# A two-router transformer block: weight halves through PSUM, fewer attention loads, and matmuls without reader

## The edit

In the first router PE multiplies the high half of each weight block by an identity matrix into PSUM (four matmuls of 512 columns), and DVE subtracts from that copy, one step later than before, where it read the high half in SBUF. In the second router PE executes matmuls whose result nothing reads: 40 before the first transposes and 8 before the transposes of every group. PE's waits at the start of a router move to the first use of what is waited for. In attention SP loads the global keys and values only when a new batch begins (and otherwise raises the semaphores by what those loads would have given), and the two pad rows come in one DMA; its loop over the spans is written out by batch.

```diff
+STIR_FIRST, STIR = 40, 8
...
+        psW = m.ps("psW", [P, 4, FFN // 2])
...
-            pe.wait_ge(wr_in, 16)
-            pe.wait_ge(ordered, ORDER_LINKS)
             if first_time:
                 pe.wait_ge(const_set, CONST_LINKS)
-            else:
-                pe.wait_ge(start, 4)
-                pe.wait_ge(wout_lo, 1)
...
             def project(g):
+                if g == 0:
+                    pe.wait_ge(start, 4)
+                    pe.wait_ge(wout_lo, 1)
                 pe.wait_ge(at_lo, g + 1)
...
+            def stir(out, times):
+
+                for _ in range(times):
+                    pe.matmul(out, c["w1"][:, 0, 0, 0:P], c["w1"][:, 0, 0, 0:GTOK], start=True, stop=True)
+
             def turn(g):
-                pe.wait_ge(xn_ready, g + 1)
                 if g > 0:
                     pe.wait_ge(kept0, g)
                     pe.wait_ge(kept1, g)
+                if not first_time:
+                    stir(psT[0][:, :], STIR)
+                pe.wait_ge(xn_ready, g + 1)
...
             def score(g):
+                if g == 0:
+                    pe.wait_ge(wr_in, 16)
...
             def places(g):
...
+                if g == 0:
+                    pe.wait_ge(ordered, ORDER_LINKS)
...
+            def copy_high(n):
+
+                pe.wait_ge(w_hi, n + 1)
+                if n > 0:
+                    pe.wait_ge(w_lo, n)
+                for q in range(4):
+                    ins = pe.matmul(psW[:, q, :], c["ident16"][:, :],
+                                    w_parts[n % 2][:, n // 2, 0, q * FFN // 2:(q + 1) * FFN // 2], start=True, stop=True)
+                ins.then_inc(w_copied, 1)
+
             def step(g):
+                if not first_time and g == -4:
+                    stir(psA[0][:, :], STIR_FIRST)
...
+                if first_time and exists(g + 2):
+                    copy_high(g + 2)
...
             def weights_low(n):
-                dve.wait_ge(w_hi, n + 1)
-                dve.scalar_tensor_tensor(w_parts[n % 2][:, n // 2, 1, :], w32[n % W_BUFS][:, :], W_FFN,
-                                         w_parts[n % 2][:, n // 2, 0, :],
-                                         ALU.mult, ALU.subtract).then_inc(w_lo, 1)
+                dve.wait_ge(w_copied, n + 1)
+                dve.scalar_tensor_tensor(w_parts[n % 2][:, n // 2, 1, :].rearrange("p (q n) -> p q n", q=4),
+                                         w32[n % W_BUFS][:, :].rearrange("p (q n) -> p q n", q=4), W_FFN,
+                                         psW[:, :, :], ALU.mult, ALU.subtract).then_inc(w_lo, 1)
...
-                if first_time and exists(g + 2):
-                    weights_low(g + 2)
+                if first_time and exists(g + 1):
+                    weights_low(g + 1)
...
-            def load_keys(i, b):
+            def load_keys(i, b, new_batch=True):
...
-                        sp.dma_start(k[b][rows, :, SPAN_K:SPAN_K + N_GLOBAL],
-                                     ks[a][of, :, bass.ds(global_keys, N_GLOBAL)]).then_inc(k_in[b], 16)
+                        if new_batch:
+                            sp.dma_start(k[b][rows, :, SPAN_K:SPAN_K + N_GLOBAL],
+                                         ks[a][of, :, bass.ds(global_keys, N_GLOBAL)]).then_inc(k_in[b], 16)
                         n += 2
...
+                sp.dma_start(k[b][PARTS * HD:P:QT, :, 0:SPAN_K],
+                             scratch["padk"][0:1, bass.ds(at, SPAN_K)].unsqueeze(1).to_broadcast(
+                                 [2, PAIRS, SPAN_K])).then_inc(k_in[b], 16)
+                n += 1
+                if not new_batch:
+                    sp.sem_inc(k_in[b], 16 * 2 * 3)
...
+            with sp.Fori(0, BATCH - 1) as j:
+                for n in range(TURNS_B):
+                    turn_over(j * TURNS_B + n, n == TURNS_B - 1)
+            for n in range(TURNS_B - 1):
+                turn_over((BATCH - 1) * TURNS_B + n, False)
```

More of the change, by code:

```diff
@@ L239, in router_phase @@
         w32 = [m.sb(f"w32_{k}", [P, 2 * FFN]) for k in range(W_BUFS)]
-        w_in, w_hi, w_lo = each("w_in", W_BUFS), m.sem("w_hi"), m.sem("w_lo")
+        w_in, w_hi, w_lo, w_copied = each("w_in", W_BUFS), m.sem("w_hi"), m.sem("w_lo"), m.sem("w_copied")
+        psW = m.ps("psW", [P, 4, FFN // 2])
         w_parts = (c["w1"], c["w2"])
@@ L1514, in attention_phase @@
     TURNS = SPANS // 2
+    TURNS_B = TURNS // BATCH
     AHEAD = 10
@@ L1554, in attention_phase @@
     taken, added = both("taken"), both("added")
-    Q_LOADS, K_LOADS, V_LOADS = 2 * 2 * TILES_S, 2 * (3 * 2 + 1), 2 + 2 * 2
+    Q_LOADS, K_LOADS, V_LOADS = 2 * 2 * TILES_S, 2 * 3 * 2 + 1, 2 + 2 * 2
     def duo(i, s):
@@ L1679, in load_queries, with load_values @@
                                          ).then_inc(q_in[b], 16)
-            def load_values(i, b):
+            def load_values(i, b, new_batch=True):
                 tok, first, _, global_keys = places(i, b)
@@ L1693, in load_values @@
                                  ).then_inc(v_in[b], 16)
-                    sp.dma_start(vg[b][rows, cols], vs[bass.ds(global_keys, N_GLOBAL), cols]).then_inc(v_in[b], 16)
+                    if new_batch:
+                        sp.dma_start(vg[b][rows, cols], vs[bass.ds(global_keys, N_GLOBAL), cols]
+                                     ).then_inc(v_in[b], 16)
+                if not new_batch:
+                    sp.sem_inc(v_in[b], 16 * 2)
             def load_gate(i, b):
@@ L1722, in _, with turn_over @@
                 load_gate(0, b)
-            with sp.Fori(0, TURNS - 1) as i:
+            def turn_over(i, new_batch):
                 for b in two:
@@ L1727, in _ @@
                     sp.nop(nofuse=True)
-                    load_keys(i + 1, b)
+                    load_keys(i + 1, b, new_batch)
                     load_queries(i + 1, b)
@@ L1731, in _ @@
                     sp.nop(nofuse=True)
-                    load_values(i + 1, b)
+                    load_values(i + 1, b, new_batch)
                     store(i, b)
                     load_gate(i + 1, b)
+            with sp.Fori(0, BATCH - 1) as j:
[3 more added lines that the diff above has]
+                turn_over((BATCH - 1) * TURNS_B + n, False)
             for b in two:
```

## The computation

```python
# x: (4, 2048, 256) float32, 8192 tokens
def ffn(x):                                   # mixture of experts, 8 experts, 2 per token
    probs = softmax(x @ Wr)
    topk_probs, topk_experts = top_k(probs, 2)
    for e in range(8):                        # gated sum, at most 2560 tokens per expert
        y = y.at[idx].add(g[:, None] * (relu(x[idx] @ W1[e]) @ W2[e]))   # 256 -> 1024 -> 256
    return y

def attention(x):                             # 16 heads of 16
    q, k, v = split(x @ Wqkv + bqkv)
    local  = softmax(q k^T / 4 where |i - j| <= 64) v
    global = softmax(q k[first 64]^T / 4) v[first 64]
    gate   = sigmoid(x @ Wg + bg)
    return ((1 - gate) * local + gate * global) @ Wout + bout

x = x + 0.5 * ffn(layernorm(x))
x = x + attention(layernorm(x))
x = x + 0.5 * ffn(layernorm(x))
```

## Where the time went without the edit

| | |
|---|---|
| median of 3 runs | 3130.72 us |
| profiled execution | 3131.81 us, span 3130.0 us |
| busy share of the span | PE 83%, DVE 55%, ACT 50%, POOL 52% |
| first router, 140 to 160 us | of 20 us: POOL busy 16.03, DVE 13.10, ACT 8.45, PE 6.87; DMA share 0.43 |
| attention, 1260 to 2060 us | of 800 us: DVE busy 758.47, ACT 653.33, PE 650.54, POOL 507.10; granted clock 0.96; DMA share 0.40 |
| second router, 2180 to 2200 us | of 20 us: PE busy 16.71, DVE 13.12, POOL 10.93, ACT 5.46; granted clock 0.66 |
| expert layers, both phases | 6528 matmuls of 128x256 f16 in the first product (L1042): mean 274 ns |
| granted clock, second router, in steps of 20 us from 2100 us | 0.59, 0.87, 0.90, 0.59, 0.66, 0.76, 0.64, 0.70, 0.67, 0.84 |

### Profiler output for the unedited kernel

One profiled execution on the slowest core, in us unless ns is written; L12 is line 12 of the kernel. 1 busy time (PEld: TensorE's weight loads), 2 busy tenths in 40 slices (PEclk: granted clock), 3 DMA queues, 4 the chain that ended last, 5 costly groups with the idle time before them and its releaser, 6 DMA issues. The chain is left out here.

```text
span 3130.0 us, 87280 instructions
## 1 busy us (share of the span) xinstructions
PE 2601.5 (83%) x27048; PEld 2252.9 (72%) x27049; DVE 1709.4 (55%) x4938; ACT 1566.1 (50%) x3496; POOL 1634.6 (52%) x1804
## 2 busy tenths in 40 slices
PE   4429999999995783888888888858857999999998
PEld 4428999999995452777777777746546999999997
DVE  7752333333332783999999999946663333333332
ACT  4314444444442563888788888833213444444443
POOL 6874444444443342666666666634673444444444
PEclk9999999999998897999999999977758999999999
DMA  8412333333333684344444344424412333333332
GB/s 274 169 39 43 49 48 49 49 48 49 49 48 61 163 205 111 75 93 92 93 92 93 92 93 92 92 83 156 163 63 36 51 48 48 49 49 48 51 48 46
DMA packets 455351, 258.22 MB, mean 82 GB/s; under 512 B 273624, under 2 KB 432985, under 8 KB 455003
## 3 DMA queue, kind: packets, MB, share of 16 engines
q1 hardware_dynamic: 394458, 184.16, 23.2%
q0 software_dynamic: 60800, 72.93, 14.1%
HBM read 166.33 MB, written 98.97 MB: 85 GB/s over the span
## 5 line engine op out<-in xcount | busy, mean ns | idle before, releaser
L1136 DVE SCALAR_TENSOR_TENSOR ffn_hT<-ffn_psH,ffn_hT 128x512 f16<-128x512 f32 x544 | 376.2, 692 | 1012.3 <-ACT ffn_hT L1098 1012.3
L1042 PE MATMUL ffn_psH<-ffn_xT,const_w 128*128 128x256 f16 x6528 | 739.8, 274 | 2.6 <-DVE ffn_xT L1129 1.6
L1056 PE MATMUL ffn_psY<-const_w,ffn_hT 128*128 x6528 | 734.9, 273 | 0.0
L1042 PEld LDWEIGHTS ffn_psH<-ffn_xT,const_w 128*128 x6528 | 640.8, 98 | 79.7 <-issue 3.4
L1056 PEld LDWEIGHTS ffn_psY<-const_w,ffn_hT 128*128 128x128 f16 x6528 | 638.8, 98 | 72.3
L1098 ACT ACTIVATE ffn_hT<-ffn_psH 128x512 f16<-128x512 f32 x544 | 324.9, 597 | 237.6 <-PE ffn_psH L1042 237.6
L1109 ACT ACTIVATE ffn_y<-ffn_psY,ffn_entry 128x256 f32<-128x256 f32 x272 | 114.2, 471 | 625.2 <-PE ffn_psY L1056 619.8
L1836 ACT ACTIVATE att_prob<-att_psS,att_shift 128x192 f32<-128x192 f32 x1024 | 347.6, 424 | 124.8 <-DVE att_probG L1892 124.5
L1772 PE MATMUL att_psT<-const_ident,att_prob 128*128 128x128 f32 x1536 | 277.7, 292 | 124.5 <-DVE att_probT L1899 122.2
L414 POOL DMA_INDIRECT scratch_list<-route_entry,route_slot_i x256 | 267.0, 1043 | 119.9 <-issue 80.6
L1620 POOL CAST att_probT<-att_prob 128x512 f16<-128x512 f32 x256 | 156.0, 609 | 308.2 <-ACT att_prob L1827 308.2
(11 more groups left out here) (182 smaller groups left out, 4347.6 us busy)
## 6 DMA issues: line engine op xcount, KB each, us to landing
att_k<-scratch_ks SPq DMA_DIRECT2D x192, 96.0 KB
route_w<-in_L_ffn_W SPq DMA_DIRECT2D x16, 1024.0 KB, 6.4
att_v<-scratch_vs SPq DMA_DIRECT2D x32, 408.0 KB, 3.3
scratch_vs<-qkv_vrow SPq DMA_DIRECT2D x16, 544.0 KB, 4.7
att_v<-scratch_vs SPq DMA_DIRECT2D x32, 272.0 KB, 3.7
att_v<-scratch_vs SPq DMA_DIRECT2D x64, 136.0 KB, 3.4
route_x<-in_L_attn_hidden_states SPq DMA_DIRECT2D x16, 512.0 KB, 7.3
scratch_acc<-in_L_attn_hidden_states SPq DMA_DIRECT2D x16, 512.0 KB, 8.0
```

Of the source, the lines that this page charges most:

```text
L1042: ins = pe.matmul(psH[f2][:, f * SLOTS:(f + 1) * SLOTS], w1[:, wh, k * FFN + col:k * FFN + col + P], xT[b][xh][:, k, :], start=(k == 0 and ...
L1056: ins = pe.matmul(psY[b][:, h * D:(h + 1) * D], hT[b][hh][:, f, h * P:(h + 1) * P], w2[:, wh, f * D:(f + 1) * D], start=(f == 0 and (wh, h ...
L1136: dve.scalar_tensor_tensor(hT[b][1][:, 2 * f2:2 * f2 + 2, :].rearrange("p f n -> p (f n)"), psH[f2][:, :], 0.0, hT[b][0][:, 2 * f2:2 * f2 ...
```

## Expected

The prediction took POOL's sends to bound the first router, DVE attention and PE the second router. Gains of 20, 3 and 10 us sum to 33: 3130.7 - 33 = 3098 us, between 3070 and 3124 us in 8 of 10 cases.

## Timing with the edit

Faster: a run takes 2.5% less time than it did.

The changed kernel takes 3051.91 us (median of 4 runs, 3051.72 to 3052.71), the kernel before beside it 3130.61 us: a ratio of 0.9746, 95% interval 0.9722 to 0.977, or 79 us less where 33 us were forecast.

The account below looks back on a forecast made before the run.

Parts of the forecast that it names:

- first term: First router: a subtraction reading PSUM leaves POOL's list sends alone, removing about 1.3 us per group; counted as 20 us.
- Attention, 3 us forecast: Attention: fewer loads ahead of the queries shorten PE's 37.9 us wait, but little reaches the end: perhaps 3 us.
- the choice of the pacemaker: Attention: DVE, busy 758 of 800 us, was taken to let little of PE's shortened wait reach the end.
- Second router, 10 us forecast: Second router: PE sets the pace; added matmuls lift the clock, saving some 20 us on the projection, 10 us net.
- the price of the added matmuls: Second router: the added matmuls take back half of the some 20 us that the projection gains at full clock.
- The case for a slower kernel: Second router: clock stays low, eight matmuls add 5.8 us a group; about 3172 us; chance of over 0.3% slower 0.07.

## Review

### Why the prediction was wrong

The kernel became 79 us faster, 3130.6 to 3051.9 us, in three separate phases: 21 us in the first router, 27 us in attention, 29 us in the second router. The forecast was 33 us. Its direction and its first term were right; it took the wrong pacemaker in attention, and it put a price on the added matmuls of the second router that the runs do not show.

- **First router, 20 us forecast, 20.6 us measured: right.** The step was that one list send in eight, the one that met DVE's 2.28 us subtraction of two SBUF inputs, took 2.30 us instead of 0.96 us, that POOL never waited, and that a subtraction with one input in PSUM would not hold it. In the changed kernel that send takes 0.96 us. With the operand alone moved back to SBUF the send took 2.29 us and the kernel 20.4 us more. The Trainium skill, SBUF — State Buffer, section "Who interferes with whom", says that a DVE instruction with two SBUF inputs contends with a GpSimd instruction that reads SBUF, and that one with at most one SBUF input doesn't, outside DVE's 2-port modes; the traces agree (2.30 us against 0.96 us).
- **Attention, 3 us forecast, 27.0 us measured: the step that failed was the choice of the pacemaker.** The forecast took DVE for it, by its 758 busy us in 800, and so let little of PE's 37.9 us of waiting for queries reach the end. It was SP. Its 40 DMA issues per span followed each other over 26.08 us, it waited for nobody, and from the sixth of the 32 spans on one followed the other after 26.0 us on the mean. SP's issuing is not in the table of busy times, but its timeline and its empty list of waits show it. DVE was busy as long after as before (775.5 and 772.8 us from first to last score): its idle time went. It is the limit that comes next: the changed kernel's spans take 25.0 us, with DVE busy 741.5 of 760 us in the middle of the phase. So the 27.0 us are mostly 26 spans at 1 us each. The trace of the kernel before held a sign of it: in the 790 us in which PE waited 37.9 us for queries, DVE waited 15.9 us for PE's transposes and 3.8 us for its scores, and the forecast let 3 us of that count.

  With the loads put back alone the kernel took 16.9 us more. The other 11 us of attention stay even then and go with the rewritten loop: 8 us lie in the last six spans, straight code in which 40 issues take about 23.1 us instead of 26; why 4 us lie in the first eight was not tested. With 16 issues of 8 bytes per span added the kernel took 32.6 us more, while a query load landed as soon after its issue as before (1.7 and 1.8 us): SP's time for issuing counts, not the bytes. One query load followed the other after about 0.49 us. The Trainium skill, DMA: Bandwidth & Descriptors, section "Issuing engines are not separate DMA queues", calls the sequencer's time to initiate a DMA usually small beside the DMA itself. For a single query load the trace agrees, 0.49 against 1.8 us to its landing; but 40 issues one after another still filled the span.
- **Second router, 10 us forecast, 29.4 us measured: the clock rose as argued, and the price of the added matmuls was wrong.** The projection's matmuls fell from 78.4 to 58.1 us, the 20 us that the forecast named. But it let the added matmuls take back half. The eight per group were busy 37.9 us in all, the 40 at the start 10.9 us, and they cost nothing that can be seen: PE's wait for DVE before the projection fell from 31.7 to 11.9 us, the clock rose for the other matmuls of the phase too, and from the fifth group on POOL sets the pace, one group in 11.13 to 11.15 us (10.7 to 15.8 us before), as in the first router, with its sends one after another. PE is no longer the limit there. Without any of these matmuls the kernel took 28.7 us more and the mean clock fell to between 0.59 and 0.78 in most stretches of 25 us; with only the 40 at the start it took 26.7 us more, and the clock fell from 0.87 in the first stretch to 0.67 in the next. Whether the 40 are needed beside the eight, and what PE's moved waits add, stays open. The case for a slower kernel, a clock that stays low under eight added matmuls, did not occur: the eight were busy 2.4 us a group (37.9 / 16), not 5.8 us.

### What to carry to other kernels

An engine that only issues DMAs has no busy time in the table: look at its timeline and at its list of waits, and where the list is empty and the issues follow each other without pause, try that queue as the pacemaker, whatever the busiest compute engine shows. Then ask which limit comes next: here it was DVE at 25.0 us a span, only 1 us below SP's 26.0. When GpSimd's operations are long at one place in each round, look for a DVE operation with two SBUF inputs beside them, and try one input from PSUM. Matmuls that nothing reads can be worth their time where PE is the limit, has short waits in every round, and its mean granted clock lies well below full speed; here a run of them at the start alone gained nothing that could be told from the spread.

### What the runs showed of the hardware

- One issue on SP took 0.30 us for 8 bytes on one partition, about 0.49 us for a query load (7.78 us for 16), 0.32 to 0.67 us for a key load and 0.75 us for a store (1.51 us for two); 40 of them took 25.2 to 26.7 us in nearly all spans of the loops with computed addresses, and about 23.1 us with constant addresses.
- An indirect DMA that GpSimd issued took 2.29 to 2.30 us beside a DVE subtraction of two SBUF inputs, 0.96 us beside the same subtraction with one input in PSUM.
- Runs with the clock held are closer together: 3051.72 to 3052.71 us with the added matmuls (four runs each), 3072.48 to 3086.45 us without them, 3068.22 to 3089.93 us with those of the start alone.
